# The first attention unit computed beside the last two expert tiles, in the score ring's banks, with two batches' scores one tile sooner

### Which function is being tuned?

```python
xn = layernorm(x)                                # 2048 tokens of 512
# attention: 8 heads of 8 elements, batches of 512 tokens
q, k, v = split(xn @ Wqk_w.T + Wqk_b), xn @ Wv_w.T + Wv_b
attn = softmax(q @ k.T) / 8
a = (attn @ v) @ Wo_w.T + Wo_b
# experts: each token goes through its two best of eight
_, top_idx = top_k(xn @ W_gate + b_gate, 2)
y = relu(xn @ W_e + b_e) of the two chosen experts, averaged
out = x + a + y
```

### What was edited?

Unit 0's logits are made after the matmuls of tile 37 (`FIRST_UNIT_AT` = 37) by `first_logits`: one matmul for each of four heads, each in its own bank of the ring (three of `ps_r` and `ps_o`). ACT takes four exponentials of 128 x 512 from these banks into `probs[:, 0]`, as jobs of the kind "first", ahead of the relu of tile 37. `probs` is placed ahead of `k_t3` in memory, so that its first half lies in the second expert's place. The attention loop starts at unit 1. Its logits half 0 wait for `rows_lo` of tile 38, its half 1 for `y_biased` of tile 38. ACT takes the exponential of unit 1 half 0 ahead of the relu of tile 38. The values of unit 0 are made in the middle of unit 1, after half 0's scores. The counts of `logits_ready` and `exp_done` are two smaller, since unit 0 has no entry in them.

The scores of batches 0 and 1 begin at tiles 5 and 21 in place of 6 and 22, and every job in the tiles moves one tile sooner. In batch 0's units ("max", 1, 1) moves from unit 0 to unit 2, the two k jobs of batch 3 from units 1 and 2 to 3 and 4, the two q jobs from 3 and 4 to 5 and 7.

```diff
-SCORES_AT = 6, 22
-assert SCORES_AT[0] + H * QT // 2 <= SCORES_AT[1] and SCORES_AT[1] + H * QT // 2 <= NS
+SCORES_AT = 5, 21
+FIRST_UNIT_AT = NS - 2
...
+        probs = sb("probs", [P, 2, HG, N], F32)
         k_t3 = sb("k_t3", [P, G, N], F32R)
         q_t3 = sb("q_t3", [P, G, N], F32R)
-        probs = sb("probs", [P, 2, HG, N], F32)
...
-            plan = {(0, 0): [("max", 1, 1)], (0, 1): [("k", 3, 0)], (0, 2): [("k", 3, 1)], (0, 3): [("q", 3, 0)], (0, 4): [("q", 3, 1)],
+            plan = {(0, 2): [("max", 1, 1)], (0, 3): [("k", 3, 0)], (0, 4): [("k", 3, 1)], (0, 5): [("q", 3, 0)], (0, 7): [("q", 3, 1)],
...
-            return {15: [("max", 0, 0)], 19: [("k", 1, 0), ("k", 1, 1)],
-                    21: [("q", 1, 0), ("q", 1, 1)], 23: [("max", 0, 1)], 31: [("max", 1, 0)], 33: [("k", 2, 0), ("k", 2, 1)],
-                    35: [("q", 2, 0), ("q", 2, 1)]}.get(n, [])
+            return {14: [("max", 0, 0)], 18: [("k", 1, 0), ("k", 1, 1)],
+                    20: [("q", 1, 0), ("q", 1, 1)], 22: [("max", 0, 1)], 30: [("max", 1, 0)], 32: [("k", 2, 0), ("k", 2, 1)],
+                    34: [("q", 2, 0), ("q", 2, 1)], FIRST_UNIT_AT: [("first", 0, j) for j in range(HG)]}.get(n, [])
...
+                if kind == "first":
+
+                    act.wait_ge(y_made, FREE_1)
+                    act.activation(probs[:, 0, g, :], ring_bank(job), ACT.Exp).then_inc(freed_by_act, 1)
+                    return
...
+            def exponentials(n, half):
+                act.wait_ge(logits_ready, 2 * n + half - 1)
+                if n == 1:
+
+                    act.wait_ge(y_made, NS)
+                if half == 0 and n >= 2:
+
+                    act.wait_ge(pv_done, n - 1)
+                act.activation(probs[:, n % 2, 2 * half:2 * half + 2, :], logit_pair(half), ACT.Exp).then_inc(exp_done, 1)
...
+                if n == NS:
+                    exponentials(1, 0)
+                if n == FIRST_UNIT_AT + 1:
+                    for job in tile_jobs(n - 1):
+                        keep(*job)
                 if n >= 1:
                     relu(n - 1)
-                    for job in tile_jobs(n - 1):
+                    for job in tile_jobs(n - 1) if n != FIRST_UNIT_AT + 1 else ():
                         keep(*job)
...
+            def first_logits(job):
+
+                rows = slice(32 * job[2], 32 * job[2] + 32)
+                wait_kept(pe, ("max", 0, 0))
+                wait_bank(pe, job)
+                pe.matmul(ring_bank(job), k_t[0][rows, 0, 0:P], q_t[0][rows, 0, :], start=True, stop=True).then_inc(misc_filled, 1)
...
-                if n >= 1:
-                    pe.wait_ge(exp_done, 2 * n + half - 1)
+                if n >= 2:
+                    pe.wait_ge(exp_done, 2 * n + half - 3)
                 elif half == 1:
                     pe.wait_ge(y_biased, NS)
...
+                else:
+                    pe.wait_ge(rows_lo, NS)
...
-                pe.wait_ge(exp_done, 2 * (n + 1))
+                if n == 0:
+                    wait_kept(pe, ("first", 0, HG - 1))
+                else:
+                    pe.wait_ge(exp_done, 2 * n)
...
-            pe.wait_ge(rows_lo, NS)
             for b in range(B):
                 for u in range(2 * HG):
                     n = 2 * HG * b + u
+                    if n == 0:
+                        continue
                     logits(b, u, 0)
                     for item in half_scores[2 * n]:
                         scores(item)
+                    if n == 1:
+                        values(0, 0)
                     for job in unit_jobs(b, u):
                         fill(*job)
                     logits(b, u, 1)
                     for item in half_scores[2 * n + 1]:
                         scores(item)
-                    if n >= 1:
+                    if n >= 2:
                         values(*divmod(n - 1, 2 * HG))
```

More of the change, by code:

```diff
@@ L50 @@
 FREE_0, FREE_1 = NT, 2 * NT
-SCORES_AT = 6, 22
-assert SCORES_AT[0] + H * QT // 2 <= SCORES_AT[1] and SCORES_AT[1] + H * QT // 2 <= NS
+SCORES_AT = 5, 21
+FIRST_UNIT_AT = NS - 2
+assert SCORES_AT[0] + H * QT // 2 <= SCORES_AT[1] and SCORES_AT[1] + H * QT // 2 <= FIRST_UNIT_AT
 FIRST_HALF, HALVES = 2, 48
-UNREAD = 0
 def attention_and_experts(nc, x, wqk, bqk, wv, bv, wo, bo, wg, bg, we, be, out):
@@ L291, in attention_and_experts @@
         user_before = {item: [other for other in ring[:n] if in_bank[other] == in_bank[item]][-1:] for n, item in enumerate(ring)}
-        KEPT = ("k", "q", "max", "turn")
+        KEPT = ("k", "q", "max", "turn", "first")
         score_no = {item: n for n, item in enumerate(item for item in ring if item[0] == "score")}
@@ L721, in _ @@
                     for half in range(2):
[L722 to L726, removed]
+                        if 2 * n + half > 2:
+                            exponentials(n, half)
                         if half == 0:
@@ L1127, in logits @@
                 n = 2 * HG * b + u
-                if n >= 1:
-                    pe.wait_ge(exp_done, 2 * n + half - 1)
+                if n >= 2:
+                    pe.wait_ge(exp_done, 2 * n + half - 3)
                 elif half == 1:
                     pe.wait_ge(y_biased, NS)
-                if half == 0 and n >= 1:
-                    for k in range(UNREAD):
-                        pe.matmul(logit_pair(0)[:, 0, :], wo_hi[:, 0:P], wo_hi[:], start=True, stop=True)
+                else:
+                    pe.wait_ge(rows_lo, NS)
                 if kt == 0 and half == 0:
@@ L1226, in _ @@
                 for job in tile_jobs(n):
-                    fill(*job)
-            pe.wait_ge(rows_lo, NS)
+                    if job[0] == "first":
+                        first_logits(job)
+                    else:
+                        fill(*job)
             for b in range(B):
```

### What does the profiler show before the change?

The page is one execution under the profiler, slowest core; times in us unless marked ns, Lnnn a source line. Parts: engine busy times, 40 slices in busy tenths (PEclk is TensorE's granted clock), DMA queues, the critical chain, the costliest instruction groups (busy, mean ns, idle before and its releaser), DMA issues.

```text
span 304.7 us, 5440 instructions
## 1 busy us (share of the span) xinstructions
PE 287.0 (94%) x1685; PEld 192.1 (63%) x1685; DVE 215.5 (71%) x442; ACT 167.8 (55%) x252; POOL 190.8 (63%) x210
## 2 busy tenths in 40 slices
PE   7888999998999999999999999997999999999983
PEld 2477988886887777777777777774333333333322
DVE  3797968937867777876777687665478897894144
ACT  0758896645332232424432223445799879869951
POOL 4187796455776665798577865355648888884000
PEclk9797999959999999999999999998799999999998
DMA  7799999934554455426444445312899999999113
GB/s 218 227 395 384 318 300 399 375 98 118 163 164 160 138 169 151 159 79 195 150 139 138 143 152 160 102 59 81 310 282 234 134 212 208 155 221 180 71 69 138
DMA packets 29402, 57.48 MB, mean 189 GB/s; under 512 B 4928, under 2 KB 5056, under 8 KB 29248
## 3 DMA queue, kind: packets, MB, share of 16 engines
q1 hardware_dynamic: 19264, 37.49, 34.1%
q0 software_dynamic: 7728, 18.62, 29.3%
q10 hardware_dynamic: 2384, 1.04, 1.2%
HBM read 38.52 MB, written 18.61 MB: 188 GB/s over the span
## 4 chain that ended last, share of the span: by engine, by line
PE 77%; DVE 8%; ACT 5%; issue 3%; DMA 3%; ACTq 2%; DVEq 0%
PE ps_l L1221 34%; PE ps_o L1153 7%; PE ps_l L1140 6%; PE ps_l L1199 6%; PE ps_l L1068 6%; DVE row_max L931 4%; DMA xn_rows<-row_mid 3%; PE ps_r L1098 3%; ACT probs L726 3%; PE ps_r L1122 3%; PE ps_l L1161 2%; PE ps_l L1053 2%; PE ps_l L1185 1%; PE ps_r L1110 1%; ACTq L603 1%
## 5 line engine op out<-in xcount | busy, mean ns | idle before, releaser
L1221 PE MATMUL ps_l<-w_split,t_hi 128*128 x312 | 100.0, 402 | 1.1 <-ACT t_hi L673 1.1
L931 DVE TENSOR_REDUCE row_max<-ps_r 128x1 f32<-128x512 f32 x112 | 73.2, 684 | 13.4 <-PE ps_r L1122 13.4
L548 POOL TENSOR_TENSOR row_mid<-row_mid,bias_o 128x512 f32<-128x512 f32 x39 | 51.9, 1331 | 40.8 <-ACT row_mid L678 40.7
L678 ACT ACTIVATE row_mid<-row_mid 128x512 f32<-128x512 f32 x39 | 24.7, 632 | 91.0 <-DVE row_mid L954 91.0
L726 ACT ACTIVATE probs<-ps_l 128x1024 f32<-128x1024 f32 x64 | 64.2, 1034 | 11.6 <-PE ps_l L1140 11.2
L1221 PEld LDWEIGHTS ps_l<-w_split,t_hi 128*128 128x128 f32 x312 | 55.9, 189 | 11.1 <-issue 1.3
L1221 PE MATMUL ps_l<-w_split,t_lo 128*128 x156 | 61.2, 392 | 0.0
L578 POOL DMA_INDIRECT acc<-expert_rows,slots_i x32 | 49.7, 1552 | 15.4 <-issue 8.8
L954 DVE TENSOR_TENSOR row_mid<-ps_l,bias_e 128x512 f32<-128x512 f32 x39 | 27.0, 692 | 31.0 <-PE ps_l L1221 29.9
L536 POOL DMA_INDIRECT row_in<-xn_rows,gather_i x39 | 39.1, 1002 | 10.6 <-ACT w_split L614 4.2
L1140 PEld LDWEIGHTS ps_l<-q_t,k_t 32*128 32x128 f32 x128 | 12.2, 188 | 37.0 <-ACT probs L726 20.0
(11 more groups left out here) (175 smaller groups left out, 414.0 us busy)
## 6 DMA issues: line engine op xcount, KB each, us to landing
expert_rows<-row_mid SPq DMA_DIRECT2D x39, 256.0 KB, 2.0
w_split<-in_L_ffn_W_e_dram SPq DMA_DIRECT2D x8, 512.0 KB, 6.2
xn_rows<-row_mid SPq DMA_DIRECT2D x16, 256.0 KB, 6.3
w_split<-in_L_ffn_W_e_dram SPq DMA_DIRECT2D x4, 1024.0 KB, 9.6
acc<-in_L_attn_x_dram SPq DMA_DIRECT2D x16, 256.0 KB, 6.6
out_dram<-res SPq DMA_DIRECT2D x16, 256.0 KB, 3.6
row_in<-in_L_attn_x_dram SPq DMA_DIRECT2D x8, 256.0 KB, 5.5
w_split<-in_L_attn_x_dram SPq DMA_DIRECT2D x8, 256.0 KB, 9.8
```

What stands on the lines that cost most here:

```text
L548: pool.tensor_tensor(row_mid[:, n % 4, :], row_mid[:, n % 4, :], bias_o[:], ALU.add).then_inc(y_done, 1)
L931: dve.tensor_reduce(row_max[:, b % 2, h, i:i + 1], ring_bank(item), AX.X, ALU.max).then_inc(freed_by_dve, 1)
L1221: mm = pe.matmul(ps_y[:, n % 2, :], a[:, n % 2, ks], rhs, start=(k == 0), stop=(k == 3 * KC - 1))
```

### What were the times without the change?

| | us |
|---|---|
| median of 3 runs | 304.85 |
| lowest and highest | 304.4, 306.14 |
| profiled execution, its own time | 306.78 |
| its span, first to last instruction | 304.7 |

### Faster or slower?

Change in run time: -1.0%.

The changed kernel takes 302.24 us in the median of 4 runs (301.2 to 304.16), the kernel before 305.5 in the median of 4 (304.4 to 307.81). The ratio is 0.9895 with an interval of 0.9857 to 0.9933: 3.2 us faster, from 2.0 to 4.4. Two later sets gave 0.9898 (0.9854 to 0.9943) and 0.9902 (0.9865 to 0.9939). I had forecast 4.5 us, in a range that holds 302.24. Ratios leave out executions more than 1.5% above the fastest of their kernel (four of 12 in the kernel of all but the first unit, two of 10 in the one without the sooner scores, one of 12 in the starved one), and medians in us hold them all.

A forecast was written before the change was run, and what follows sets the result against it. PE's idle time behind tile 38 and the clock fall after it were taken as the loss: +0.6 -0.85 +0.74 -5.3 +0.35 gives -4.5, so 306.78 becomes 302.3 us, range 299.3 to 303.6.

The forecast's parts named there:

- What bounds the transition: Behind tile 38: PE's order and clock count; PE stands idle, then the clock is at half for 6.8 us.
- the two rivals put to the test: Behind tile 38, set for the experiments: gain is the clock kept up, or unit 0's work beside the tiles; no chances given.
- 1.67 in the two waits, about 3.4 in 6.8 us at half speed: From 207.86 to unit 8 in the kernel before: how the 5.3 us loss divides, the rest small.
- my 17.5 us of work: From 207.86 to unit 8 at 230.68: PE's work in units 0 to 7, out of 22.82 us.
- First logits and DVE: Between tiles 37 and 38: first logits cost 0.55 (0.43 to 0.58), the DVE wait 0.1 (0 to 0.4).
- The wait for the low part: Before tile 38: DVE lays out maxima ahead of the rows' low part; charged 0.1, from 0 to 0.4.
- The start of the attention: Units 1 to 7: tile 38 ends at 208.45, unit 8 starts at 226.2 against 230.68, including 0.35 of waits.
- the 0.74: Before unit 8: +0.74 for a job said to have stood behind unit 7 and now to stand before unit 8.
- the 0.85 of unit 0: Start of attention: unit 0's own PE work without values and scores, 0.85 us, taken out of the attention.
- Behind unit 8 and the row additions: From unit 8 on: same work and order, so 4.5 us reach the end; row additions start near 215.7.
- The rival of late additions: POOL's queue: late row additions make DVE and PE wait; 307.4 at 11 us later; chance of slower 0.03.
- 1 us of allowance for a shorter fall: In the bounds 299.8 to 302.4: the clock loss of before may be 1 us smaller in other executions.

The follow-up runs named there:

- the kernel of all but the first unit: Changed kernel's sooner scores and moved jobs, maxima of group (1, 1) laid out later, but unit 0 left behind tile 38: 307.29 us, 0.9999 of before.
- the one without the sooner scores: Changed kernel with the scores and tile jobs put back at the places of the kernel before: 306.01 us, 0.9985 of before.
- the starved one: Changed kernel with one wait added, unit 2's first logits waiting for POOL's add of tile 38: 306.06 us, 0.9997 of before.
- fillers alone: Kernel before with eight unread matmuls on PE, three before unit 0's second logits and five before unit 1's first: 304.22 us, 0.9948 of before.
- the mend: Changed kernel with the maxima of group (1, 1) laid out behind the low part of tile 38: 302.14 us, 0.9862; again 301.87, 0.9883 of before.
- the two further traces: Kernel before, unchanged, traced twice more: 303.85 and 303.41 us.

### Why was the prediction right, and where its terms were off?

**What bounds the transition.** Right. PE's idle time behind tile 38 and the clock that falls after it are what unit 0's move removes: fillers alone keep the clock (2.1 us), one wait more brings the fall back (3.0 us), and without unit 0's move nothing is gained but what the fillers give. Of the two rivals put to the test, that unit 0's place alone counts and that the clock alone counts, each holds for about half. One label was wrong: the layout at 207.28 that delays the bias belongs to the group (1, 1), not (1, 0).

**How the loss divides.** The step "1.67 in the two waits, about 3.4 in 6.8 us at half speed" failed, though its sum of 5.3 held. With fillers and a full clock unit 8 still starts at 20.68, 3.2 above my 17.5 us of work. From 207.86 to 211.31 it was 3.45 us for 0.85 of work, so the waits were 2.6. A bracket counts idle time from the end of the last matmul, which is 0.50 behind its start, while in steady flow the next group starts 0.43 behind or less; and the late `lay_max` held up the job at 208.50 without a bracket at all. I should have taken the waits from the starts. Half of the low stretch was too much for the clock: PE stood for 0.4 us of it (210.9 to 211.31), and its groups take 1.6 to 1.8 times as long at half clock, not twice (0.79 for 0.50, 1.90 for 1.05).

**First logits and DVE.** I took 0.65 for both (carried on as 0.59, for which no row stands); measured 1.14 to 1.3. The form of the first logits was costed well: with the mend, the tiles take 0.5 to 0.8 more than in the kernel before. The wait for the low part was named and put at 0.1, from 0 to 0.4; it was 0.45. I had counted the layout (0.85 + 0.19) from the maxima's end but let the rest of the low part run beside the first logits in full; the second instruction took 0.32, and PE's next tile comes some 0.2 behind the low part's end.

**The start of the attention.** Right: I had 17.75 us from the end of tile 38 to unit 8 (208.45 to 226.2), and three traces give 17.76, 17.76 and 17.75. That hits closer than its terms: PE runs ahead, then waits 0.58 for DVE's maxima at the job of unit 2, where I had it wait for ACT. ACT's exponentials took 2.07 us (forecast 2.2), the values were unhindered. In the sum, the 0.74 is not a job that stood behind unit 7: units 0 to 7 have six jobs in both kernels. It is the job ("max", 1, 1) that the 0.85 of unit 0 holds, and that comes back in unit 2.

**Behind unit 8 and the row additions.** Right: 70.3 to 70.6 us in both kernels, and the additions start at 214.93, so none is held up. The rival of late additions had no ground.

**The size.** 4.5 forecast, 3.2 measured. By the traces it is 4.2 against the first trace: 5.1 behind the tiles as forecast, less 1.1 in the tiles where I had 0.6, and 0.25 more gained behind unit 8. Against the two further traces it is 2.7 to 3.0, because the clock there lay low for 3.4 us only. I took the profiled execution as typical, with 1 us of allowance for a shorter fall in the range and none in the value. Its own time, 306.78, lay 1.9 above the median, and that was the sign. Its mean granted clock was 0.964; of the 61 timed executions on record 8 are as low, and half have 0.977 or more. So the 302.3 that I had from 306.78 - 4.5 hits 302.24 by luck: a start 1.3 too high and a gain 1.3 too large cancel. How the lengths of the fall behind tile 38 are spread over the timed runs isn't known, since only three executions of the kernel before were traced and the mean clock holds the falls elsewhere too.

### What carries over to other kernels?

When a stage gives way to another, count from start to start on the bounding engine how much longer the passage takes than its work, and then look at the clock behind it: here a stand of 1.68 us cost 3.0 more in the clock, in the one execution of the starved kernel that was traced. Put work that needs nothing of the late results into the stage before, but look at what else is ordered there: the scores had to go a tile sooner to free the banks, and that put a small DVE instruction ahead of one that PE waits for. And if the profiled run is slower than the median, a part of what it shows lost may not be lost in others.

### What did the runs show of the hardware?

The clock's low stretch behind the same idle time (0.60 and 1.07 us) differs between executions of the same kernel: 6.8, 3.4 and 3.4 us. The Trainium skill (TensorE: Matmul & The Clock Gate, "Part 1: The HAM clock gate") says, of the start of a kernel, that the same kernel can differ in how many matmuls run at the low clock; the traces show such a difference in mid-kernel. In all seven traces with a fall behind or beside tile 38 it is one of these two lengths, 3.4 us in four and 6.8 in three. In the trace of the first unit without the sooner scores it fell in the midst of a dense expert tile, 1.2 us after PE had gone back to work at 208.42; in the starved kernel at 213.4, 1.5 us after PE's stand had ended at 211.93. So a fall can come in a stretch in which PE is busy, and since the added wait alone brought it in the starved kernel, its cause can lie ahead of that stretch.

A DVE instruction of 128 x 16 took 0.85 and 0.84 us where POOL's add of 128 x 512 ran beside it (adds from 202.18 to 203.47 and from 203.69 to 204.98; the instruction ended 0.04 behind each), and 0.18 in the kernel without the sooner scores, where DVE came to it at 207.44 and no add ran. In the kernel with the maxima laid out later it started at 204.85, later within such an add (203.80 to 205.09), took 0.28 us and again ended 0.04 behind it. The Trainium skill (SBUF — State Buffer, "SBUF: two separate sides") describes a pair of ports that VectorE and GpSimd share and that one of them holds for a whole instruction. The ends agree with it; no run here took POOL's add away alone.
